# Causal attention and the fold of the wide heads' weights in one block, with earlier loads and later semaphore clears

## What was changed

The causal attention block and the fold block become one block, `causal_and_fold`, in which the wide weights' transposes and masks stand ahead of the causal projections, and the products A and B behind the causal attention. The causal norm's block is gone; its norm runs in the merged block. The weights of both are loaded by SyncE during the second local mlp, and the last local block waits for them. The binary weights are loaded in the binary norm's block. The semaphores are grouped anew (new sets begin ahead of the local stage, of each mlp, of the merged block and of the binary stage); a set that is done is cleared on SyncE inside a block of the next set. Only the last set is still cleared in a block of its own. In the merged block B is copied by ScalarE instead of VectorE. In the diff, the block with `load(sp)` stands in `norm_to_channels`; `local_mlp` has the same two calls behind its own loads. The parts of the merged block that are left out are those of the two blocks before: on VectorE the masks (masked, bmask, bwide) and the causal attention, on ScalarE the copies of the causal channels (cT) in two halves, the causal weights and the causal attention, on TensorE the wide weights' transposes, 8 and 8 token transposes, the causal weights' transposes and the causal attention, and behind `x_added` the products B, the bias products, the transposes of hn and the cb products.

```diff
+class FoldInputs:
...
+    LOADS = 3 + 1 + 3 + 1 + 6
+    def load(self, sp, d, loaded):
+        for i, w in enumerate((self.wq, self.wk, self.wv)):
+            sp.dma_start(self.raw[:, i, :], w).then_inc(loaded, 16)
...
 def local_stage(nc, g, d, weights):
...
-        norm_to_channels(nc, g, "local_norm", yT)
+        norm_to_channels(nc, g, "local_norm", yT, lambda sp: None)
+        g.release_retired()
         for layer in range(2):
             local_attention(nc, g, d, yT, layer)
-            local_mlp(nc, g, d, yT, layer)
-        channels_to_x(nc, g, "local_end", yT)
+            g.next_semaphores()
+            weights_loaded = g.sems.new(f"weights_loaded{layer}")
+            local_mlp(nc, g, d, yT, layer, lambda sp: weights.load(sp, d, weights_loaded) if layer == 1 else None)
+            g.release_retired()
+        channels_to_x(nc, g, "local_end", yT, lambda sp: sp.wait_ge(weights_loaded, 16 * weights.LOADS))
...
+        @block.sync
+        def _(sp):
+            load(sp)
+            g.clear_retired(sp)
...
+def causal_and_fold(nc, g, name, A, B, cb, hT, scale, w):
...
+        @block.sync
+        def _(sp):
+            g.clear_retired(sp)
...
+        @block.vector
+        def _(dve):
+            order = Order(dve, dve_order)
+            norm_vector(dve, order, g.x[:, :, :], hn[:, :, :], sq[:, :, :], st, steps, 1)
+            dve.sem_inc(cn_ready, 1)
+            dve.wait_ge(rows_made, 1)
+            dve.wait_ge(w_ready, 2)
...
+            norm_vector(dve, order, g.x[:, :, :], hn[:, :, :], sq[:, :, :], st, steps, 2)
+            dve.sem_inc(hn_ready, 1)
+            dve.wait_ge(bias_product, 1)
...
+        @block.scalar
+        def _(act):
...
+            take_weights(0)
+            norm_scalar(act, hn[:, :, :], sq[:, :, :], st, steps, 1)
+            take_weights(1)
...
+            act.wait_ge(a_product, 1)
+            act.activation(A[:, :, 0:P], lo.rearrange("p (h c) -> p h c", c=P), ACT.Copy, scale=scale)\
+                .then_inc(a_copied, 1)
+            norm_scalar(act, hn[:, :, :], sq[:, :, :], st, steps, 2)
+            act.wait_ge(b_product, 1)
+            act.activation(B[:, :, :], hi.rearrange("p (h c) -> p h c", c=P), ACT.Copy).then_inc(b_copied, 1)
+            act.wait_ge(hn_transposed, 1)
+            act.activation(hT[:, :], hi, ACT.Copy).then_inc(hT_ready, 1)
...
         @block.tensor
         def _(pe):
...
+            pe.wait_ge(masks_ready, 1)
+            for h in range(HEADS):
+                last = pe.matmul(ps[:, h * P:(h + 1) * P], masked[:, 0, h, :], wT[:, 1, h // per, :],
+                                 start=True, stop=True)
+            last.then_inc(a_product, 1)
+            pe.wait_ge(masks_ready, 2)
+            pe.wait_ge(m["x_added"], 1)
...
 def binary_stage(nc, g, d):
...
+        norm_to_channels(nc, g, "binary_norm", hT, load)
+        g.release_retired()
+        binary_product(nc, g, hT, w, scale, bias, loaded)
...
 class Globals:
+    def next_semaphores(self):
+        self.retired, self.sems = self.sems, Semaphores(self.nc, ExitStack())
+    def clear_retired(self, sp):
+        for sem in self.retired.held:
+            sp.sem_clear(sem)
+    def release_retired(self):
+        self.retired.ctx.close()
+        self.retired = None
```

More of the change, by code:

```diff
@@ L151, in transpose_tokens @@
     last.then_inc(done, 1)
[L154 to L171, removed]
@@ L1680, with local_stage @@
 TOKENS = BATCHES * SEQ
-def local_stage(nc, g, d):
+def local_stage(nc, g, d, weights):
     with ExitStack() as ctx:
@@ L2180, in _, with local_mlp @@
             output(BATCHES - 1)
-def local_mlp(nc, g, d, yT, layer):
+def local_mlp(nc, g, d, yT, layer, load):
     hid = d["L0_ffn_w2"].shape[1]
@@ L2338, in _, with __init__ @@
             out(slices - 1)
-def causal_stage(nc, g, d):
-    with ExitStack() as outer:
-        so = Stage(nc, outer, g.sems, "causal")
-        hT = so.sb("hT", [P, TOKENS])
-        norm_to_channels(nc, g, "causal_norm", hT)
-        causal_attention(nc, g, d, hT)
-def causal_attention(nc, g, d, hT):
-    with ExitStack() as ctx:
-        s = Stage(nc, ctx, g.sems, "causal_attn")
-        raw = s.sb("raw", [P, 3, P])
-        wT = s.sb("wT", [P, 3, P])
-        bcol = s.sb("bcol", [P, 3])
+class FoldInputs:
+    def __init__(self, s, d, name):
+        self.wq, self.wk, self.wv = (d[f"{name}_W{n}"].rearrange("c h e -> c (h e)") for n in "qkv")
+        self.biases = [d[f"{name}_b{n}"].rearrange("h e -> (h e)") for n in "qkv"]
+        self.wo = d[name + "_Wo"].rearrange("h e c -> (h e) c")
+        self.bo = d[name + "_bo"]
+        self.nb = nb = self.wq.shape[1] // P
+        self.raw = s.sb("raw", [P, 3, nb * P])
+        self.wo_sb = s.sb("wo", [P, nb, P])
+        self.bcol = s.sb("bcol", [P, 3, nb])
+        self.bo_rows = s.sb("bo_rows", [P, P])
+        self.causal_raw = s.sb("causal_raw", [P, 3, P])
+        self.causal_bcol = s.sb("causal_bcol", [P, 3])
+    LOADS = 3 + 1 + 3 + 1 + 6
+    def load(self, sp, d, loaded):
+        for i, w in enumerate((self.wq, self.wk, self.wv)):
+            sp.dma_start(self.raw[:, i, :], w).then_inc(loaded, 16)
+        sp.dma_start(self.wo_sb[:, :, :], self.wo.rearrange("(j p) c -> p j c", p=P)).then_inc(loaded, 16)
+        for i, b in enumerate(self.biases):
+            sp.dma_start(self.bcol[:, i, :], b.rearrange("(j p) -> p j", p=P), allow_slow_non_contiguous=True)\
+                .then_inc(loaded, 16)
+        sp.dma_start(self.bo_rows[:, :], self.bo.partition_broadcast(P)).then_inc(loaded, 16)
+        for i, n in enumerate("qkv"):
+            sp.dma_start(self.causal_raw[:, i, :], d["L1_attn_W" + n]).then_inc(loaded, 16)
+            sp.dma_start(self.causal_bcol[:, i:i + 1], column(d["L1_attn_b" + n])).then_inc(loaded, 16)
@@ new lines, in causal_and_fold @@
+def causal_and_fold(nc, g, name, A, B, cb, hT, scale, w):
+    nb = w.nb
+    per = HEADS // nb
+    dh = P // per
+    with ExitStack() as ctx:
+        s = Stage(nc, ctx, g.sems, name + "_fold")
+        hn = s.sb("hn", [P, TILES, P])
+        sq = s.sb("sq", [P, TILES, P])
+        st = s.sb("st", [P, 3, TILES])
+        wT = s.sb("wT", [P, 3, nb, P])
+        masked = s.sb("masked", [P, 2, HEADS, P])
+        head_rows = s.sb("head_rows", [P, per])
+        bmask = s.sb("bmask", [P, 2, nb, per])
+        bwide = s.sb("bwide", [P, 2, nb, P])
+        c_all = s.sb("c_all", [P, HEADS])
+        c0 = s.sb("c0", [P, HEADS])
+        orow = s.sb("orow", [P, P])
+        cT = s.sb("cT", [P, TOKENS])
+        causal_wT = s.sb("causal_wT", [P, 3, P])
@@ L2364, in causal_attention @@
         oT = s.sb("oT", [P, TOKENS])
-        names = ("loaded w_transposed w_ready q_product k_product v_product q_ready k_ready v_ready scores_ready "
-                 "peaks_ready exp_done normalized mixed o_ready o_transposed inverse_ready").split()
+        names = ("causal_w_transposed causal_w_ready q_product k_product v_product q_ready k_ready v_ready scores_ready "
+                 "peaks_ready exp_done normalized mixed o_ready o_transposed inverse_ready x_added").split()
         m = {n: s.sem(n) for n in names}
-        transposed = [s.sem(f"transposed{i}") for i in range(2)]
+        probs_turned = [s.sem(f"probs_turned{i}") for i in range(2)]
         probsT_copied = [s.sem(f"probsT_copied{i}") for i in range(2)]
+        rows_made, steps = s.sem("rows_made"), NormSteps(s)
+        cn_ready, cn_transposed, cT_ready = s.sem("cn_ready"), s.sem("cn_transposed"), s.sem("cT_ready")
+        hn_ready, hn_transposed, hT_ready = s.sem("hn_ready"), s.sem("hn_transposed"), s.sem("hT_ready")
+        w_transposed, w_ready = s.sem("w_transposed"), s.sem("w_ready")
+        bias_masks_ready = s.sem("bias_masks_ready")
+        masks_ready, a_product, a_copied = s.sem("masks_ready"), s.sem("a_product"), s.sem("a_copied")
+        b_product, b_copied = s.sem("b_product"), s.sem("b_copied")
+        bias_product, c_ready, cb_product = s.sem("bias_product"), s.sem("c_ready"), s.sem("cb_product")
+        dve_order, pool_order = s.sem("dve_order"), s.sem("pool_order")
         ps = g.ps
         lo, hi = ps[:, 0:TOKENS], ps[:, TOKENS:2 * TOKENS]
+        SUMS = 2 * BANK
+        CB = 3 * BANK
+        PART = 3 * nb * P // 2
+        EARLY_ROWS = 8
+        causal_w_ps = ps[:, 2 * BANK:2 * BANK + 3 * P]
         block = ctx.enter_context(nc.Block())
@@ L2375, in _ @@
         def _(sp):
-            for i, n in enumerate("qkv"):
-                sp.dma_start(raw[:, i, :], d["L1_attn_W" + n]).then_inc(m["loaded"], 16)
-                sp.dma_start(bcol[:, i:i + 1], column(d["L1_attn_b" + n])).then_inc(m["loaded"], 16)
+            g.clear_retired(sp)
+        @block.gpsimd
+        def _(pool):
+            order = Order(pool, pool_order)
+            order.done(pool.memset(head_rows[:, :], 1.0))
+            order.done(pool.affine_select(out=head_rows[:, :], in_=head_rows[:, :], compare_op=ALU.is_ge, fill=0.0,
```

(213 more changed lines are left out.)

173 lines of the change are left out of this document (12 added, 161 removed).

## The computation

```python
x = x + causal_attention(layernorm(x), Wq, bq, Wk, bk, Wv, bv)      # one head of 128 channels
x = x + cross_attention(layernorm(x), ctx_1024, ...)                # 16 heads of 64 channels
x = x + clip(layernorm(x) @ sign(weights).T * scale + bias, -100, 100)
```

## Where the time went without the edit

| what | value |
|---|---|
| time, median of 3 | 3510.68 us (3503.75 to 3511.58) |
| the profiled execution's own time | 3510.78 us |
| its span in the profile | 3509.1 us |
| TensorE matmul busy | 3081.4 us (88%) |
| VectorE busy | 2376.5 us (68%) |
| ScalarE busy | 1986.6 us (57%) |
| GpSimd busy | 445.8 us (13%) |
| mean granted TensorE clock | 0.93 of full speed |

### Its profile

One profiled execution on the slowest core, in us unless ns is written; L12 is line 12 of the kernel. 1 busy time (PEld: TensorE's weight loads), 2 busy tenths in 40 slices (PEclk: granted clock), 3 DMA queues, 4 the chain that ended last, 5 costly groups with the idle time before them and its releaser, 6 DMA issues. The chain is left out here.

```text
span 3509.1 us, 64346 instructions
## 1 busy us (share of the span) xinstructions
PE 3081.4 (88%) x20932; PEld 2315.5 (66%) x20932; DVE 2376.5 (68%) x4295; ACT 1986.6 (57%) x4279; POOL 445.8 (13%) x560
## 2 busy tenths in 40 slices
PE   7589999996388878884699999999999999999995
PEld 4323333332255435543699999999989999999995
DVE  5788888884266646653377777777767777777774
ACT  6347776675266546642266565655656656565553
POOL 3100000000133123300111010101101111010100
PEclk8789999998588979996699999999999999999997
DMA  5421111113200000000100000000000000000000
GB/s 172 146 58 49 48 50 47 45 52 14 31 1 0 7 16 1 0 7 27 29 1 0 10 0 10 1 0 10 0 11 0 0 10 0 1 0 0 1 0 15
DMA packets 149031, 76.42 MB, mean 22 GB/s; under 512 B 101026, under 2 KB 139580, under 8 KB 148860
## 3 DMA queue, kind: packets, MB, share of 16 engines
q1 hardware_dynamic: 148860, 74.36, 8.4%
HBM read 52.77 MB, written 21.17 MB: 21 GB/s over the span
## 5 line engine op out<-in xcount | busy, mean ns | idle before, releaser
L687 DVE TENSOR_TENSOR L_xattn_heads_plo<-banks,L_xattn_heads_phi 128x512 fp32r<-128x512 f32 (+1 forms) x1024 | 555.0, 584 | 324.1 <-ACT L_xattn_heads_phi L624 323.9
L624 ACT ACTIVATE L_xattn_heads_phi<-banks 128x512 fp32r<-128x512 f32 (+1 forms) x1024 | 470.3, 519 | 280.7 <-PE banks L518 280.4
L1484 DVE TENSOR_REDUCE L_xattn_heads_peaks<-banks 128x1 f32<-128x802 f32 x512 | 493.1, 988 | 100.8 <-PE banks L1351 96.8
L700 DVE TENSOR_REDUCE L_xattn_heads_peak<-banks 128x1 f32<-128x1024 f32 (+1 forms) x512 | 482.7, 982 | 105.5 <-PE banks L500 105.1
L1465 ACT ACTIVATE L_xattn_heads_probsT<-banks 128x512 f32<-128x512 f32 (+1 forms) x832 | 433.7, 600 | 180.3 <-PE banks L1400 175.5
L543 PE MATMUL banks<-L_xattn_heads_phi,L_xattn_heads_khi 128*128 128x256 f32 (+1 forms) x1664 | 509.0, 306 | 0.0
L648 ACT ACTIVATE L_xattn_heads_probs<-banks,L_xattn_heads_shift 128x1024 f32<-128x1024 f32 (+1 forms) x512 | 472.4, 936 | 35.4 <-DVE L_xattn_heads_shift L708 34.6
L518 PE MATMUL banks<-ident,L_xattn_heads_probs 128*128 128x128 f32 (+1 forms) x3328 | 475.7, 275 | 2.8 <-DVE L_xattn_heads_plo L687 2.8
L545 PE MATMUL banks<-L_xattn_heads_phi,L_xattn_heads_klo 128*128 128x256 f32 (+1 forms) x1664 | 468.3, 281 | 0.0
L544 PE MATMUL banks<-L_xattn_heads_plo,L_xattn_heads_khi 128*128 128x256 f32 (+1 forms) x1664 | 467.9, 281 | 0.0
L498 PE MATMUL banks<-L_xattn_heads_chi,L_xattn_heads_qhi 128*128 128x512 f32 (+1 forms) x1024 | 367.4, 359 | 19.9 <-DVE L_xattn_heads_clo L693 11.3
(11 more groups left out here) (364 smaller groups left out, 4658.6 us busy)
## 6 DMA issues: line engine op xcount, KB each, us to landing
L_xattn_keys<-front_parts SPq DMA_DIRECT2D x24, 400.2 KB, 4.7
L_xattn_kstack<-L_xattn_keys SPq DMA_DIRECT2D x64, 150.1 KB
L_xattn_values<-front_values SPq DMA_DIRECT2D x8, 936.0 KB, 3.7
L_xattn_values<-L_xattn_values SPq DMA_DIRECT2D x32, 234.0 KB
L_xattn_kstack<-L_xattn_keys SPq DMA_DIRECT2D x64, 100.1 KB
front_raw<-in_ctx_dram SPq DMA_DIRECT2D x8, 768.0 KB
L_xattn_heads_raw<-in_ctx_dram SPq DMA_DIRECT2D x8, 768.0 KB
L_xattn_kstack<-L_xattn_keys SPq DMA_DIRECT2D x64, 50.0 KB
```

The lines of the kernel that those rows point to most:

```text
L624: act.activation(turned_into(phi, k, q, j), turned_group(turned[j], j), ACT.Copy)\
L687: dve.tensor_tensor(turned_into(plo, k, q, j), turned_group(turned[j], j), turned_into(phi, k, q, j), ALU.subtract).then_inc(plo_ready, 1)
L700: ins = dve.tensor_reduce(peak[:, q, i:i + 1], score[:, c0:c1], AX.X, ALU.max)
L1484: dve.tensor_reduce(peaks[parity][:, 2 * q + i, c % 2:c % 2 + 1], half[c % 2][:, :, 0:WINDOW_KEYS], AX.XY, ALU.max).then_inc(chunk_taken, 1)
```

## Expected

The prediction took serial joints around the wide heads' long stage, with one engine working at a time, as the place of gain: 15.9 + 6 + 26.4 + 5 = 53.3 us, perhaps a few more by overlap; forecast 3456 us, range 3446 to 3467.

## On the chip

Run time went down by 1.7%.

The changed kernel takes 3447.72 us (median of 4, 3443.20 to 3450.12), the kernel before 3507.22 us beside it (median of 4, 3502.01 to 3511.58). The ratio is 0.983, with a 95% interval from 0.9816 to 0.9843: 59.5 us less. The profiled execution took 3450.12 us and its span is 3448.4 us, 60.7 us less than the span before.

A forecast was written before the change was run, and what follows sets the result against it.

The forecast's parts named there:

- The clears: Semaphore clears before the local, causal and binary norms: run inside busy blocks, 0.3 us kept per switch, they save 15.9 us.
- The causal front: From the causal norm's first instruction to the first projection, 22.0 us: with the weights already there, 6 us come off.
- The weights are now there: Reason given for taking 6 us off between the causal norm's start and the first projection.
- The fold: From the residual add's end to the cb products' end: 53.2 us falls to 26.8 us, 26.4 us off.
- at their slow rate: The cb products, behind the second norm, were left at their slow rate, 6.92 us, within the 26.8 us that stays.
- the allowance of 4 us for bias products: Behind the residual add: 4 us allowed for bias products that TensorE has not finished when the second norm is ready.
- The binary weights: At the binary norm: the bias load VectorE waited for, about 5 us behind the norm block, runs under the norm: 5 us.
- The heads at a lower clock: Rival: the heads' stage, about 1750 us, meets a 3.5% lower granted clock, costing 61 us; slower overall had chance 0.02.
- a further overlap: Products A and B overlapping with the norm behind the residual add may give a few more us beyond the sum.

## Afterwards

### Why the prediction was right

The forecast was 3456 us (3446 to 3467); 3447.7 us were measured. The main cause is at the joint between the local stage and the wide heads: from the last local block to the heads' first transfer it took 135.7 us and takes 89.7 us, 46.0 of the 60.7 us between the two profiled executions. The largest part of that is the fold, whose stretch from the causal residual add to the heads fell from 54.0 to 24.5 us, mainly because the wide weights' transposes, copies and masks were done in the causal stage's waits, so that the products A and B did not have to wait for them. With the fold's work put back behind the causal attention, the loads and clears left as changed, the kernel took 3464.2 us, 16.5 us more, and the stretch was 45.8 us. The 8.2 us from there to 54.0 us stayed off: the product A began 8.3 us earlier than in the kernel before, 2.1 us of them for the clear that is gone, and the rest with no load to wait for, where TensorE had waited 8.9 us.

- *The clears, 15.9 us off.* Right: the idle times before the local, the causal and the binary norm went from 5.8, 7.76 and 3.36 us to 0.3 us each, 16.0 us. With the clears put back in blocks of their own, three idle times of 5.8, 7.9 and 5.0 us stood there again, 17.8 us more than after; two profiled executions then took 3462.7 and 3464.5 us. The median, 3473.1 us, holds some 8 us more that no trace shows.
- *The causal front, 6 us off.* Right: from the norm's start to the first causal projection 22.04 us became 15.79 us. The reason was only half right. "The weights are now there" is worth little by itself: with the loads moved to the merged block's start this front took 17.9 us, 2.1 us more, and the kernel 3450.8 us, because the norm of about 10.5 us covers the load. What counted is that load and norm share one block, so that neither stands behind the other.
- *The fold, 53.2 to 26.8 us.* Right in its mechanism, 3.1 us too little: from the add's end to the end of the cb products 23.7 us were measured. The mis-sized term is the cb products, "at their slow rate" 6.92 us; they took 4.08 us, at a granted clock (TensorE's, as a share of full speed) of 0.90 against 0.51 before, so at the higher of the clock's two levels for most of them. The norm's transposes were 1.3 us shorter too (3.47 and 2.20 us), and the allowance of 4 us for bias products was 1 us short: the norm was ready at 1641.3 us and TensorE free for its transposes at 1646.35 us, 5 us later. The 3.1 us are no firm part of the change but the luck of the clock in that execution: of three other traces in which the fold's work was ordered as in the changed kernel, one took 23.7 us to the same point and two took 26.9 us, the forecast's 26.8 us, with cb products of 6.3 us.
- *The causal attention between, taken as unchanged.* It came out 2.8 us shorter (47.60 to 44.80 us), most of it in the 16 projections, 9.74 us before and 7.11 us after. Before, TensorE had waited 6.6 us for the weights and then transposed them for 0.9 us just ahead of the projections, and their granted clock was 0.73, with the first ones at the lower of the two levels; after, it had been transposing up to 1 us ahead, and their granted clock was 1.00. The mean granted clock of the whole attention rose from 0.79 to 0.85. That the transposing is the cause is not shown: in one trace of the kernel with the clears put back, the same transposes stood 1 us ahead, the projections took 9.17 us at 0.77, and the attention took 47.3 us. In four traces of kernels with this merged block order the attention took 44.8 to 47.3 us, in two of the kernel before 47.6 us each, so these 2.8 us are not firm either.
- *The binary weights, 5 us.* Right: 21.40 to 16.41 us from the norm's start to the signs of the weights.
- *The heads at a lower clock, up to 61 us.* It did not come. From the heads' first transfer to the binary norm's start it took 1755.4 us before, with 3.4 us of idle time in it, and 1755.0 us after, with 0.3 us: about 2.6 us more for the heads themselves, at a granted clock of 0.98 instead of 0.99.

The sum was 53.3 us and the matching rows give 59.5 us: 3.1 us in the fold, 2.8 us in the causal attention and 0.3 us of rounding. To these 6.2 us comes the starting point, 3.5 us: the forecast counted from 3510.7 us, and the kernel before, timed again, stood at 3507.2 us. Against them stand the 1.4 us that the forecast of 3456 us took off beyond its sum for a further overlap (3510.7 - 53.3 is 3457.4 us). So it was 8.3 us too high. That the rows' 59.5 us equal the difference of the two medians is in part chance, since code that did not change differed by up to 5.4 us between the two traces.

### What to carry to other kernels

Read the joints between long stages from the idle column, not from busy shares: this kernel's TensorE was 88% busy, and nearly all of the 59 us lay in the joints, where engines waited for one another or for a load. Work that depends only on weights can be done in the waits of the stage before; there it cost nothing (the causal front took 15.8 us with it and without it), while behind the stage it cost 16.5 us. A load gains little from an earlier place than that where some other work of the same block covers it: a load that TensorE waited 8.6 us for, under a norm of 10.5 us, put the first projection 2.1 us back.

### What the runs showed of the hardware

Semaphore clears on SyncE are not free. The block behind the causal stage clears 28 semaphores by the code and held VectorE for 2.07 us; that behind the wide stage clears 51 and held it for 3.36 us. Less the 0.3 us of a block's switch, an estimate from the rows after, that is 60 to 63 ns each.

The same instructions took lengths that fall into two groups: the attention of one local layer took 266.5 us once and 274.8 to 274.9 us three times in two traces of the kernel before, and either 265.9 to 268.7 or 273.9 to 274.9 us in the traces of all other kernels. Rows of the windows view, for a whole layer's attention and for the stretch from 137 to 160 us behind its start, before (second layer) and second trace of before (first layer); the columns behind POOL's busy time are the granted clock, the DMA share and GB/s:

```profile
1250.80:1525.60 274.80, 226.49 (x1056) 137.13 (x1056) 164.86 (x264) 162.31 (x392) 87.19 (x48) 0.86 0.02 6
1388.20:1411.10 22.90, 20.15 (x95) 13.20 (x95) 15.33 (x27) 13.63 (x33) 7.83 (x4) 0.85 0.00 1
```

```profile
925.40:1191.90 266.50, 215.62 (x1056) 128.37 (x1056) 164.74 (x264) 161.02 (x391) 87.19 (x49) 0.91 0.02 6
1062.80:1085.70 22.90, 19.52 (x97) 12.59 (x96) 15.37 (x28) 14.56 (x37) 6.33 (x3) 0.93 0.00 0
```

The granted clock of the whole layer is 0.86 in the longer one and 0.91 in the shorter one, and 0.85 and 0.93 in the stretch shown; what decides which of the two lengths comes is not shown. So a difference of 8 us in code that did not change is no finding at all, and the stretches that the change touches are better read one by one than from the sum.
